# New tables of turns for all five engines, with the same 73 matmuls of zeros in other places

### What does this kernel compute?

```python
def _L0_attn_ref(x, Wq, bq, Wk, bk, Wv, bv, Wo, bo):      # 16 heads of 8, window of 128 keys
    q = apply_rope(proj(Wq, bq)) * Dh ** (-0.5)
    k = apply_rope(proj(Wk, bk))
    v = proj(Wv, bv)
    scores = jnp.einsum('bhqd,bhkd->bhqk', q, k)
    scores = jnp.where(blocked[None, None], -jnp.inf, scores)
    probs = jax.nn.softmax(scores, axis=-1)
    out = jnp.einsum('bhqk,bhkd->bhqd', probs, v)
    return jnp.einsum('bsd,ed->bse', out, Wo) + bo

def _L0_ffn_ref(x, Wg, ...):     # the best of 8 experts for each token: layernorm, W1, gelu, W2
def _L1_attn_ref(x, ...):        # a gated linear recurrence over the 256 tokens, then a small MLP
def _L1_ffn_ref(x, ...):         # two layers: local attention (8 heads of 64, windows of 64), then
                                 # layernorm, w1, a * gelu(g), w2
```

### What was edited?

No stage, wait, buffer or shape is changed. Only the turns differ, in all of the tables. TensorE has the same stages and the same 73 matmuls of zeros. Before the first `scores(0)` of the attention (turn 49 before, 46 after) stand 37 of them before and 35 after; the third `xT` stands ahead of it before and behind it after. The core of the diff:

```diff
 # block 0 attention, SyncE: loads (0 is cT, 1 the first modulation matrices, 2 x of sequence 0,
 # 3 ident, 4 and 6 and 14 projection matrices, 5 vec, 12 and 13 the other modulation matrices)
-            (load(0), 0, (1,)),
-            (load(1), 0, (4,)),
-            (load(2), 0, (2,)),
-            (load(3), 0, (5,)),
-            (load(4), 0, (13,)),
-            (load(5), 0, (6,)),
-            (load(6), 0, (0,)),
+            (load(0), 0, (5,)),
+            (load(1), 0, (2,)),
+            (load(2), 0, (0,)),
+            (load(3), 0, (1,)),
+            (load(4), 0, (10,)),
+            (load(5), 0, (14,)),
+            (load(6), 0, (3,)),
...
 # block 0 attention, TensorE
-            (first_modulations, 0, (15,)),
-            (xT, 0, (13, 30, 46, 107,)),
-            (proj_q, 0, (18, 31, 59, 112,)),
-            (out_bias, 0, (32,)),
-            (proj_k, 0, (20, 37, 65, 118,)),
-            (proj_v, 0, (22, 42, 80, 143,)),
-            (scores(0), 0, (49, 84, 122, 171,)),
+            (first_modulations, 0, (13,)),
+            (xT, 0, (15, 31, 50, 109,)),
+            (proj_q, 0, (16, 33, 62, 113,)),
+            (out_bias, 0, (43,)),
+            (proj_k, 0, (19, 36, 68, 117,)),
+            (proj_v, 0, (29, 38, 80, 145,)),
+            (scores(0), 0, (46, 82, 119, 175,)),
...
-            (modulations, 0, (41,)),
+            (modulations, 0, (32,)),
...
-            (stay_warm, 0, (0, 1, 2, 3, 4, 5, 6, 7, 8, 9, 10, 11, 12, 14, 16, 17, 19, 21, 23, 24, 25, 26, 27, 28, 29, 33, 34, 35, 36, 38, 39, 40, 43, 44, 45, 47, 48, 51, 54, 60, 76, 78, 83, 88, 135, 151, 154, 216, 226, 256, 260, 261, 266, 268, 276, 283, 289, 291, 292, 293, 294, 296, 299, 301, 305, 310, 313, 315, 316, 317, 318, 319, 320,)),
+            (stay_warm, 0, (0, 1, 2, 3, 4, 5, 6, 7, 8, 9, 10, 11, 12, 14, 17, 18, 20, 21, 22, 23, 24, 25, 26, 27, 28, 30, 34, 35, 37, 39, 40, 41, 42, 44, 45, 52, 59, 71, 72, 73, 76, 79, 104, 114, 115, 161, 164, 165, 258, 265, 275, 276, 280, 282, 285, 286, 293, 295, 296, 298, 303, 304, 308, 309, 310, 311, 316, 317, 318, 319, 320, 322, 323,)),
 # block 0 attention, VectorE
-            (silu_c, 0, (3,)),
+            (silu_c, 0, (2,)),
             (first_modulations, 0, (4,)),
-            (measure, 0, (1, 7, 9, 14,)),
-            (normalise, 0, (2, 8, 10, 26,)),
+            (measure, 0, (1, 5, 11, 13,)),
+            (normalise, 0, (3, 8, 14, 42,)),
 # block 0 attention, GpSimd
-            (clear, 0, (0, 9,)),
+            (clear, 0, (0, 2,)),
 # block 0 attention, ScalarE
-            (modulations, 0, (0,)),
-            (regroup, 0, (1, 2,)),
+            (modulations, 0, (1,)),
+            (regroup, 0, (0, 2,)),
 # local layers, TensorE
-            (xT, 0, (304, 323, 339, 355,)),
-            (proj(0), 0, (321, 331, 345, 364, 431, 442, 454, 465,)),
-            (proj(1), 0, (324, 335, 348, 365, 432, 443, 456, 469,)),
+            (xT, 0, (302, 321, 340, 358,)),
+            (proj(0), 0, (315, 329, 347, 365, 431, 439, 453, 466,)),
+            (proj(1), 0, (324, 332, 349, 367, 432, 445, 456, 470,)),
...
```

More of the change, by code:

```diff
@@ L323, in sync @@
         return (
-            (load(0), 0, (1,)),
-            (load(1), 0, (4,)),
-            (load(2), 0, (2,)),
-            (load(3), 0, (5,)),
-            (load(4), 0, (13,)),
-            (load(5), 0, (6,)),
-            (load(6), 0, (0,)),
-            (load(7), 0, (9,)),
-            (load(8), 0, (7,)),
+            (load(0), 0, (5,)),
[5 more added lines that the diff above has]
+            (load(6), 0, (3,)),
+            (load(7), 0, (8,)),
+            (load(8), 0, (6,)),
             (load(9), 0, (16,)),
-            (load(10), 0, (12,)),
-            (load(11), 0, (11,)),
+            (load(10), 0, (15,)),
+            (load(11), 0, (13,)),
             (stack, 0, (17, 21, 25, 31,)),
@@ L338, in sync @@
             (row(1), 0, (20, 26, 30, 35,)),
-            (load(12), 0, (14,)),
+            (load(12), 0, (11,)),
             (row(2), 0, (22, 27, 32, 36,)),
-            (load(13), 0, (15,)),
+            (load(13), 0, (12,)),
             (row(3), 0, (23, 28, 33, 37,)),
             (load_late, 0, (18,)),
-            (load(14), 0, (3,)),
-            (load_rope(0, in_rope), 0, (8,)),
-            (load_rope(1, in_rope_k), 0, (10,)),
+            (load(14), 0, (4,)),
+            (load_rope(0, in_rope), 0, (7,)),
+            (load_rope(1, in_rope_k), 0, (9,)),
         )
@@ L543, in tensor @@
[L543 to L572, removed]
@@ new lines, in tensor @@
+            (xT, 0, (15, 31, 50, 109,)),
[4 more added lines that the diff above has]
+            (scores(0), 0, (46, 82, 119, 175,)),
+            (scores(1), 0, (47, 83, 121, 176,)),
+            (scores(2), 0, (48, 86, 124, 180,)),
+            (scores(3), 0, (49, 91, 127, 181,)),
+            (scores(4), 0, (51, 97, 130, 184,)),
+            (neg_t(0), 0, (54, 89, 137, 185,)),
@@ new lines, in tensor @@
+            (scores(5), 0, (53, 98, 135, 189,)),
+            (neg_t(1), 0, (56, 103, 144, 196,)),
+            (scores(6), 0, (55, 101, 138, 190,)),
+            (scores(7), 0, (57, 102, 143, 193,)),
+            (scores_t(0), 0, (63, 95, 142, 197,)),
+            (scores(8), 0, (58, 105, 148, 198,)),
+            (scores_t(1), 0, (65, 96, 146, 202,)),
+            (scores(9), 0, (60, 107, 149, 206,)),
+            (scores_t(2), 0, (66, 99, 151, 203,)),
+            (scores_t(3), 0, (69, 122, 154, 210,)),
@@ new lines, in tensor @@
+            (neg_t(2), 0, (67, 116, 155, 208,)),
+            (scores(10), 0, (61, 108, 157, 212,)),
+            (scores_t(4), 0, (70, 123, 159, 211,)),
+            (scores(11), 0, (64, 112, 158, 216,)),
+            (scores_t(5), 0, (77, 126, 160, 220,)),
+            (values(0), 0, (74, 118, 163, 215,)),
+            (scores_t(6), 0, (85, 128, 178, 221,)),
+            (back(0), 0, (75, 120, 166, 222,)),
+            (values(1), 0, (81, 131, 171, 230,)),
+            (neg_t(3), 0, (78, 125, 169, 224,)),
@@ new lines, in tensor @@
+            (scores_t(7), 0, (87, 129, 179, 226,)),
+            (back(1), 0, (84, 134, 174, 233,)),
+            (scores_t(8), 0, (88, 132, 182, 228,)),
+            (values(2), 0, (94, 139, 188, 240,)),
+            (scores_t(9), 0, (90, 133, 183, 234,)),
+            (scores_t(10), 0, (92, 136, 187, 235,)),
+            (back(2), 0, (100, 141, 192, 243,)),
+            (scores_t(11), 0, (93, 140, 194, 238,)),
+            (values(3), 0, (106, 147, 200, 246,)),
+            (back(3), 0, (110, 152, 204, 248,)),
@@ L723, in vector @@
[L723 to L739, removed]
+            (measure, 0, (1, 5, 11, 13,)),
+            (normalise, 0, (3, 8, 14, 42,)),
+            (out_bias, 0, (15,)),
+            (rotate(0), 0, (6, 10, 26, 49,)),
+            (rotate(1), 0, (7, 12, 32, 50,)),
+            (masks, 0, (9,)),
@@ new lines, in vector @@
+            (maxima(0), 0, (16, 33, 51, 75,)),
+            (maxima(1), 0, (17, 34, 53, 76,)),
+            (maxima(2), 0, (18, 36, 54, 79,)),
+            (maxima(3), 0, (19, 37, 55, 83,)),
+            (maxima(4), 0, (20, 38, 56, 84,)),
+            (maxima(5), 0, (21, 39, 58, 85,)),
+            (maxima(6), 0, (22, 41, 59, 89,)),
+            (maxima(7), 0, (23, 43, 61, 90,)),
+            (maxima(8), 0, (24, 44, 62, 93,)),
+            (maxima(9), 0, (25, 45, 63, 97,)),
+            (maxima(10), 0, (27, 46, 68, 101,)),
@@ L740, in vector @@
+            (maxima(11), 0, (28, 47, 70, 102,)),
+            (divide(0), 0, (31, 52, 71, 105,)),
+            (divide(1), 0, (35, 57, 77, 112,)),
+            (divide(2), 0, (40, 60, 88, 117,)),
+            (divide(3), 0, (48, 64, 94, 121,)),
+            (modulations, 0, (29,)),
+            (gated_bias, 0, (30,)),
+            (add, 0, (66, 81, 103, 124,)),
+            (stats, 0, (67, 82, 104, 125,)),
         )
@@ L788, in gpsimd @@
             (blocked(2), 0, (12, 26, 40, 56,)),
[L789 to L792, removed]
+            (blocked(3), 0, (13, 28, 41, 61,)),
+            (blocked(4), 0, (14, 29, 43, 62,)),
+            (blocked(5), 0, (15, 30, 44, 64,)),
+            (blocked(6), 0, (18, 31, 46, 65,)),
             (blocked(7), 0, (19, 32, 47, 68,)),
             (blocked(8), 0, (20, 33, 48, 69,)),
[L795 to L798, removed]
+            (blocked(9), 0, (21, 35, 51, 70,)),
+            (blocked(10), 0, (22, 36, 52, 71,)),
+            (blocked(11), 0, (23, 37, 53, 72,)),
+            (deviation, 0, (42, 49, 60, 77,)),
         )
@@ L907, in scalar @@
[L907 to L915, removed]
+            (high_half, 0, (4, 9, 24, 46,)),
+            (copy_neg(0), 0, (11, 28, 52, 80,)),
@@ new lines, in scalar @@
+            (copy_neg(1), 0, (12, 35, 57, 86,)),
+            (exps(0), 0, (14, 32, 56, 87,)),
+            (exps(1), 0, (15, 33, 60, 90,)),
+            (exps(2), 0, (16, 36, 62, 91,)),
+            (exps(3), 0, (19, 42, 65, 96,)),
+            (copy_neg(2), 0, (17, 40, 64, 95,)),
+            (exps(4), 0, (20, 43, 66, 97,)),
```

(185 more changed lines are left out.)

190 lines of the change are left out of this document (33 added, 157 removed).

### Where does the old version spend its time?

How to read it: one execution, slowest core, us unless ns; L and a number is a source line. 1 busy time by engine, 2 the same in 40 slices (tenths; PEclk the granted TensorE clock), 3 DMA queues, 4 the chain that set the end, 5 groups by cost and what they waited for, 6 DMA issues and landing times.

```text
span 376.7 us, 8484 instructions; the slowest of 8 cores (372.7 to 376.7 us)
## 1 busy us (share of the span) xinstructions
PE 333.3 (88%) x2971; PEld 245.5 (65%) x2971; DVE 268.3 (71%) x664; ACT 234.5 (62%) x627; POOL 206.9 (55%) x238
## 2 busy tenths in 40 slices
PE   6899988998999979887966999999986889999995
PEld 3456656675876646554744677788874556788894
DVE  5354845655786566889999889645699999954365
ACT  2102544555768678898586497796454568887752
POOL 4227542552445525446858688835267898783420
PEclk9569999999999999999699699999999999999999
DMA  5634202011000910001001140310100131011001
GB/s 106 153 84 97 74 22 72 9 43 45 3 1 22 269 32 1 2 14 65 6 17 42 62 137 3 81 44 2 39 19 12 49 91 50 3 44 44 3 2 56
DMA packets 17105, 18.03 MB, mean 48 GB/s; under 512 B 3886, under 2 KB 13736, under 8 KB 17064
## 3 DMA queue, kind: packets, MB, share of 16 engines
q1 hardware_dynamic: 16824, 17.30, 16.7%
q10 hardware_dynamic: 240, 0.20, 0.3%
HBM read 7.46 MB, written 0.52 MB: 21 GB/s over the span
## 4 chain that ended last, share of the span: by engine, by line
PE 48%; DVE 23%; SPq 9%; issue 8%; ACT 7%; DMA 3%; POOL 2%; DVEq 0%; ACTq 0%; POOLq 0%
SPq L262 7%; PE bank L1935 4%; PE bank L2001 4%; PE bank L1950 3%; PE bank L1911 3%; PE bank L1894 3%; PE bank L1813 3%; DVE l_ra L2116 3%; DVE l_ss L2125 3%; DVE l_rb L2120 2%; PE bank L126 2%; PE bank L2012 2%; DVE l_qkT L2149 2%; PE bank L1864 2%; PE bank L180 2%
## 5 line engine op out<-in xcount | busy, mean ns | idle before, releaser
L765 POOL TENSOR_SCALAR_AFFINE_SELECT a_probs<-a_probs 128x512 f32<-128x512 f32 x48 | 29.7, 634 | 36.5 <-ACT a_probs L853 36.2
L2373 ACT ACTIVATE l_probs<-bank,l_negm 128x128 f32<-128x128 f32 x128 | 45.2, 384 | 3.0 <-DVE l_negm L2157 2.8
L2263 POOL TENSOR_TENSOR l_qk<-l_ra,l_rb 128x512 f32<-128x512 f32 x32 | 40.8, 1285 | 7.3 <-DVE l_rb L2120 7.2
L682 DVE TENSOR_REDUCE a_negm<-bank 128x2 fp32r<-128x512 f32 (+1 forms) x48 | 32.0, 687 | 17.9 <-PE bank L432 13.0
L2278 POOL TENSOR_TENSOR l_probs<-l_probs,l_rec 128x512 f32<-128x512 f32 x32 | 32.9, 1040 | 16.0 <-DVE l_rec L2164 16.0
L2271 POOL TENSOR_TENSOR l_qk<-l_qk,l_rn 128x512 f32<-128x512 f32 x32 | 33.5, 1063 | 5.9 <-DVE l_rn L2141 5.7
L1813 PE MATMUL bank<-l_wsplit,l_hsplit 128*128 128x512 f32 x96 | 31.7, 445 | 2.4 <-DVE l_rb L2120 1.5
L120 ACT ACT_TABLE_LOAD x25 | 32.1, 1283 | 1.2 <-PEq L2542 0.8
L853 ACT ACTIVATE a_probs<-bank 128x512 f32<-128x512 f32 x48 | 27.0, 591 | 8.7 <-PE bank L476 8.4
L2373 ACT ACTIVATION_READ_ACCUMULATOR l_probs<-bank,l_negm 128x1 f32 x128 | 28.7, 224 | 0.0
L1864 PE MATMUL bank<-ident,l_qk 128*128 128x128 f32 x128 | 21.2, 290 | 8.2 <-DVE l_qkT L2149 5.6
(11 more groups left out here) (261 smaller groups left out, 898.1 us busy)
## 6 DMA issues: line engine op xcount, KB each, us to landing
l_hv<-l_hsplit SPq DMA_DIRECT2D x8, 256.0 KB, 2.5
l_ve<-l_v SPq DMA_DIRECT2D x8, 256.0 KB, 3.2
a_k_dense<-a_qk_halves SPq DMA_DIRECT2D x12, 128.0 KB
l_wqkv<-in_wqkv SPq DMA_DIRECT2D x2, 768.0 KB, 5.9
a_q_apart<-a_qk_halves SPq DMA_DIRECT2D x42, 32.0 KB
l_hs<-l_h SPq DMA_DIRECT2D x8, 128.0 KB, 2.0
l_ve<-l_v SPq DMA_DIRECT2D x8, 128.0 KB, 3.4
l_w<-in_w SPq DMA_DIRECT2D x2, 341.0 KB, 5.3
```

The lines of the kernel that those rows point to most:

```text
L682: nc.vector.tensor_reduce(negm[:, p, h:h + n, 0 if k == 0 else 1], sbank[at % 2][:, :].rearrange("p (h k) -> p h k", h=n), axis=AX_X, op=A ...
L2263: nc.gpsimd.tensor_tensor(qk[:, p, c, :, :], ra[:, c % 2, :, :], rb[:, c % 2, :, :], ALU.add).then_inc(s_sum, 1)
L2373: last = nc.scalar.activation(probs[:, c, k, :], sbank[c % 2][:, k * P:(k + 1) * P], ACT.Exp, bias=negm[:, p, c, k:k + 1], accum_out=rsum[ ...
```

### What were the times without the change?

| what | value |
|---|---|
| time, median of 3 (lowest to highest) | 378.19 us (377.33 to 379.22) |
| profiled execution, span of its slowest core | 376.7 us (cores 372.7 to 376.7) |
| PE busy | 333.3 us, 88% |
| DVE busy | 268.3 us, 71% |
| ACT busy | 234.5 us, 62% |
| POOL busy | 206.9 us, 55% |
| chain that ended last | PE 48%, DVE 23%, SPq 9%, issue 8%, ACT 7%, DMA 3%, POOL 2% |
| matmuls of zeros (L126) | 73, 27.0 us busy, 2.2% of the chain |
| granted clock of TensorE in 10 to 20 us, 20 to 30 us | 0.50, 0.72 |
| the same in 180 to 190, 200 to 210, 210 to 220 us | 0.70, 0.82, 0.84 |
| the same in every stretch listed from 220 us on | 1.00 |

### What did the forecast say?

The prediction took the opening as one dependence chain from first load to last store, TensorE at half clock from about 10 us. Gains of 1.3, 0.8 and 1.2 us (3.3), less 0.9, gave 375.8 us; range 372.8 to 379.2.

### What happened to the run time?

The edit cost 2.2% of the run time.

The changed kernel takes 385.9 us (384.89 to 388.15), against 378.28 us (377.33 to 379.22) for the kernel before: a ratio of 1.0223, with a 95% interval of 1.019 to 1.0255. It is slower by 7.6 us, where 375.8 us was predicted and 379.2 us was the upper end.

A forecast was written before the change was run, and what follows sets the result against it.

The forecast's parts named there:

- first step: Opening: silu, first modulation matmuls and x moved ahead, so the first modulated hidden state follows its transposes; 1.3 us less.
- second step: First scores: the third sequence's transposes and two matmuls of zeros leave the stretch ahead; 0.8 us less if stacked queries arrived.
- third step: Start of the local layers: five of six matmuls of zeros go behind the first projection; 1.2 us less.
- the clock falls: Another TensorE idle gap brings half clock: some 5 us more than the gain, 381 us; slower by over 0.5%: 0.18.
- all new waits: Whole kernel: 0.9 us taken back from the gains for new waits in the otherwise reshuffled tables.

### Why was the prediction wrong?

The forecast was 375.8 us, faster by 2.4 us; the kernel takes 385.9 us, slower by 7.6 us. The loss comes from the new order of the opening, the first 30 us, up to the first sequence's scores, on all five engines. With the opening of before and everything behind it changed, the kernel took 379.09 us, within its interval the same as the 378.49 us of the kernel before beside it.

**The main cause: a memset on GpSimd, moved from behind the second low halves to turn 2, blocks VectorE at the start of the chain.** Before, it started at 33.33 us; now it runs from 6.78 to 10.29 us, and VectorE's silu, begun at 7.55 us, ends at 10.32 us: 2.77 us in place of 0.17. The first hidden state starts at 12.50 us and not 9.77. With this one turn put back the changed kernel took 382.54 us (3.4 us less); with this one turn changed in the kernel before, it took 381.32 us (3.1 us more). By the Trainium skill, page "SBUF — State Buffer", section "Who interferes with whom", `tensor_scalar` can enter a mode with two ports, of which one pair is shared with GpSimd, and whichever starts first has the pair for its whole instruction while "the other fully blocks". The traces agree on the blocking: the silu and, where it came first, the normalisation (3.56 us in place of 0.60) end within 0.2 us of the memset's end. On which of the two is first the records are no finer guide than some 0.05 us: on one core the silu's starts at 6.75 us, the memset's at 6.78, and the silu takes 3.57 us all the same. The prediction asked what each instruction stands behind and not what runs beside it, and its sum had no term for the turn of this memset, which was in the diff.

**The first step, "the silu ahead of the normalisation lets the first hidden state follow its transposes, 1.3 us less", failed twice.** The silu ran into the memset. And without the memset, the hidden state started at 8.5 to 10.0 us over the cores, median 9.2, where it was 9.1 to 10.2, median 9.6: 0.4 us less and not 1.3. It did follow the transposes, but these end at 9.98 us on the slowest core and no longer at 8.44: in the new order they stand on TensorE behind the first modulation matmuls, which wait for the silu, and the silu waits for the condition vector. That vector, now the sixth load, landed only at about 7.3 us, and on the slowest core the silu began at 7.67 us against 7.86 before. The loads are not the cause of the loss, though: with them alone in their old order the kernel took 385.2 us.

**The second step, "transposes and matmuls of zeros leave the front of the first scores, 0.8 us less if the stacked queries have arrived", had the condition wrong.** On no core had the queries arrived when TensorE got there: it idles 1.13 to 3.29 us for them, where before six of the eight cores did not wait. What left the front of the scores used to run during that transfer, and besides the transposes (0.33 us) and zeros (0.43 us) it was the other modulations' 20 matmuls (2.29 us), which the prediction did not list. On seven cores a stretch at half clock begins at 33.0 to 35.7 us, close behind the idle, and the second sequence's scores come 20.2 to 21.7 us after the first's on six cores, against 18.8 to 19.3. On the eighth core the clock held after an idle of 2.37 us, and the distance stayed 18.9 us; what decides whether it falls was not isolated. With the memset late the kernel took 382.54 us; with TensorE's old order up to the first scores as well it took 379.78 us, and the distance went back to 18.8 to 19.4 us. This term was not 0.8 us of gain but some 2.8 us of loss. It is lost on the slowest core and not on the median one, as the spans show (means over the executions that the ratios use; memset early or late is this one turn on GpSimd, rest is everything behind the opening):

| kernel | median core | slowest core |
|---|---|---|
| before | 374.1 us | 376.3 us |
| changed | 377.9 us | 384.3 us |
| before, memset early | 377.9 us | 379.4 us |
| changed, memset late | 373.7 us | 380.2 us |
| changed, memset late and TensorE's old opening | 375.0 us | 377.6 us |
| old opening, new rest | 373.2 us | 376.6 us |
| new opening, old rest | 378.4 us | 380.6 us |

The early memset costs the median core about 4 us in either kernel. With it out of the way the changed kernel's median core is no slower than before, but its slowest lies 6.5 us above the median and not 2.2; with TensorE's old opening it is 2.6 us. With both put back 1.6 us of loss remain (379.78 against 378.2 us), which no run assigns.

**The third step, "an earlier first projection of the local layers, 1.2 us less", missed its next wait.** The matmuls of zeros left, but the projection now stands on TensorE behind a broadcast of the recurrence's norms, which waits for GpSimd; and GpSimd's squaring took 2.06 us in place of 0.61, since VectorE's tensor_tensor over 1,536 elements (1.75 us, both inputs in SBUF) began 0.16 us before it. It is the same collision with the sides exchanged, and the Trainium skill has it in the same section: a VectorE instruction with two SBUF inputs contends with a GpSimd one that reads SBUF. The trace agrees, but no run took this one away alone. The projection starts 3.0 us after its weights, not 2.2: 0.8 us lost and not 1.2 gained. It does not account for the 7.6 us, though: the same 2.06 us and 3.0 us stand on every core of the kernel with the old opening and the new rest, which as a whole lost nothing.

**The rival "the clock falls", priced at 381 us, was right in kind and is part of the second term.** Its price does not follow from its words: 5 us more than the gain, on the slower side of 378.2 us, gives 383.2 us, and no row had the 5 us. It was looked for in the local layers and came in the attention, and later on some cores: 0.86 and 0.82 in 90 to 120 us on the slowest, where the slowest core before had 1.00. What starts those later stretches on some cores and not on others was not isolated. The old rest with the new opening took 382.64 us, 3.3 us less than the new rest with it. By the table this too is a matter of the slowest core: the median cores are level (378.4 and 377.9 us). In the old rest the third sequence's transposes still stand ahead of the first scores, and the distance of the scores is 18.8 to 18.9 us on seven of eight cores; whether that is the whole difference was not tested.

**The range** (372.8 to 379.2 us) ended 1.0 us above the kernel before, and the sum allowed 0.9 us for all new waits. One collision of 2.6 us and idles of 1.1 to 3.3 us, both in the first 35 us, show how wide that should have been.

### What carries over to other kernels?

When an order of turns changes, look at what each instruction now runs beside, not only at what it stands behind: here a GpSimd memset of 3.51 us cost over 3 us because it ran in the few microseconds in which one short VectorE instruction starts everything. Work ahead of a wait may only be filling it: taking it away then gains nothing, and here it came with idles and half clock on most cores and a loss of some 2.8 us. Look at the median core as well as the slowest: a delay of all cores and a spread between them have different causes. To find which part of a large reorder costs, splice the two orders at a stage that both have, run both halves, then change single turns.

### What did the runs show of the hardware that was not expected?

- A VectorE tensor_scalar on only 8 fp32 elements per partition, beside a GpSimd memset of 3.51 us, ended only with it: 2.77 us in place of 0.17 on the slowest core, 2.49 to 3.57 us over the eight. With 128 elements, two took 3.56 us in place of 0.60. The memset took 3.51 us each time.
- GpSimd paid as well: 2.06 us in place of 0.61 for a 128x256 tensor_tensor that began 0.16 us behind a VectorE tensor_tensor of 1.75 us.
- The cores of one kernel, with the same instructions on each, lay 6.6 us apart: 369.5 us at a mean granted clock of 0.982 and 376.1 us at 0.955, with the old opening and the new rest.
